# Grouping two key blocks in an attention loop, and loading projection weights with a cast instead of from a staged copy

### What does this kernel compute?

```python
xn = layernorm(layernorm(x)) * gamma
q, k, v = xn @ Wq, *split(xn @ Wkv)
q = rotary(q) * 64 ** -0.5
k = rotary(k)
kt = einsum('bhnd,hde->bhne', k, W_bilinear)
sim = einsum('bhid,bhjd->bhij', q, kt)
x = x + (softmax(sim) @ v) @ Wo
ln = layernorm(x)
w, idx = top_k(ln @ Wg.T + bg, 2)
y_e = relu(ln @ W1[e].T + b1[e]) @ W2[e].T + b2[e]
out = x + sum_e(comb[:, e] * y_e)
```

### What was edited?

The scratch tensors and the six casting transfers at the start go; each weight load reads the f32 weights and casts on the way, on GpSimd's queue in place of SyncE's. In the score pass the 16 blocks are taken two at a time, with all four score matmuls of two blocks first, then the four output matmuls of the two blocks before, and then the two exponentials.

```diff
-    kpre = dt("kpre", [2, 128, 4096], BF16).ap()
-    vpre = dt("vpre", [2, 128, 4096], BF16).ap()
-    qpre = dt("qpre", [2, 128, 4096], BF16).ap()
...
-        pre_done = None
-        for half in range(2):
-            for nm, dstp, col0, wsrc in (("k", kpre, 0, wkv), ("v", vpre, D, wkv),
-                                         ("q", qpre, 0, wq)):
-                pre_done = P.dma("pre", "gsdma", ... , serialize=True)
-        P.labels["predone"] = P.labels[pre_done]
...
                 def wload(which, half):
                     sbuf = a_wstg[half]
-                    srcp = {"k": kpre, "v": vpre, "q": qpre}[which][half]
-                    l_w = P.dma(f"ws{half}", "sync", dma(sbuf[:, 0:4 * D], srcp),
-                                waits=[wstg_free[half], "predone"])
+                    r0 = half * 512
+                    if which == "k":
+                        src = wkv[r0:r0 + 512, 0:D]
+                    elif which == "v":
+                        src = wkv[r0:r0 + 512, D:2 * D]
+                    else:
+                        src = wq[r0:r0 + 512, 0:D]
+                    src = src.rearrange("(c p) f -> p c f", p=128)
+                    dst = sbuf.rearrange("p (c f) -> p c f", f=D)
+                    l_w = P.dma(f"ws{half}", "gsdma", dma(dst, src),
+                                waits=[wstg_free[half]])
...
-                    for js in range(16):
-                        emit_sims(js)
-                        emit_exps(js)
-                        if js >= 1:
-                            emit_avs(js - 1)
+                    for p in range(8):
+                        emit_sims(2 * p)
+                        emit_sims(2 * p + 1)
+                        if p >= 1:
+                            emit_avs(2 * p - 2)
+                            emit_avs(2 * p - 1)
+                        emit_exps(2 * p)
+                        emit_exps(2 * p + 1)
+                    emit_avs(14)
                     emit_avs(15)
```

### Where does the old version spend its time?

One profiled execution on the slowest core, in us unless ns is written; L12 is line 12 of the kernel. 1 busy time (PEld: TensorE's weight loads), 2 busy tenths in 40 slices (PEclk: granted clock), 3 DMA queues, 4 the chain that ended last, 5 costly groups with the idle time before them and its releaser, 6 DMA issues. The chain is left out here.

```text
span 4946.6 us, 41844 instructions; the slowest of 8 cores (4936.1 to 4946.6 us)
## 1 busy us (share of the span) xinstructions
PE 3584.9 (72%) x15474; PEld 1328.1 (27%) x15474; DVE 971.4 (20%) x1750; ACT 1629.0 (33%) x1747; POOL 16.3 (0%) x32
## 2 busy tenths in 40 slices
PE   1554437777775434777777661799999999999999
PEld 0111101111111111111111121344444444444444
DVE  1333351111112344111111434111110011100111
ACT  0111105777773110577777201111112211122111
POOL 0000000000000000000000000000000000000000
PEclk9777657888887666788888675899999999999999
DMA  5111100000001110000000060003113030303031
GB/s 98 47 64 68 60 0 0 1 1 1 1 1 64 55 56 38 0 1 1 1 1 1 0 140 13 1 5 64 35 35 56 13 68 1 69 1 68 13 82 43
DMA packets 22474, 156.30 MB, mean 32 GB/s; under 512 B 2924, under 2 KB 3053, under 8 KB 14982
## 3 DMA queue, kind: packets, MB, share of 16 engines
q0 software_dynamic: 6000, 75.86, 8.7%
q1 hardware_dynamic: 16278, 77.77, 4.3%
HBM read 221.03 MB, written 14.68 MB: 48 GB/s over the span
## 5 line engine op out<-in xcount | busy, mean ns | idle before, releaser
L673 ACT ACTIVATE arena<-PB,arena 128x1024 bf16<-128x1024 f32 x1024 | 1101.5, 1111 | 426.1 <-PE PB L664 418.3
L693 PE MATMUL PB<-arena 128*128 128x512 bf16 x2048 | 702.1, 428 | 299.7 <-ACT arena L673 272.4
L1038 PE MATMUL PB<-arena 128*128 128x512 bf16 x4096 | 894.0, 379 | 30.3 <-ACT arena L1019 28.8
L1012 PE MATMUL PB<-arena 128*128 128x512 bf16 x4096 | 892.1, 380 | 0.0
L1019 ACT ACTIVATE arena<-PB,arena 128x512 bf16<-128x512 f32 x512 | 351.7, 687 | 1443.7 <-PE PB L1012 1443.7
L1038 PEld LDWEIGHTS PB<-arena 128*128 128x128 bf16 x4096 | 396.2, 98 | 520.8 <-issue 51.5
L1012 PEld LDWEIGHTS PB<-arena 128*128 128x128 bf16 x4096 | 401.0, 98 | 485.4 <-issue 5.2
L1054 DVE SCALAR_TENSOR_TENSOR arena<-PB,arena 128x512 f32<-128x512 f32 x256 | 192.3, 751 | 1628.4 <-PE PB L1038 1410.1
L664 PE MATMUL PB<-arena 64*128 64x512 bf16 x2048 | 441.9, 440 | 0.0
L693 PEld LDWEIGHTS PB<-arena 128*128 128x128 bf16 x2048 | 138.0, 100 | 644.0 <-issue 642.6
L709 DVE COPY arena<-PB 1x512 f32<-1x512 f32 x64 | 44.1, 689 | 1341.0 <-PE PB L693 1341.0
(11 more groups left out here) (132 smaller groups left out, 1304.4 us busy)
## 6 DMA issues: line engine op xcount, KB each, us to landing
arena<-w1t POOLq DMA_DIRECT2D x8, 4096.0 KB, 26.5
arena<-w2t POOLq DMA_DIRECT2D x8, 4096.0 KB, 26.3
arena<-x_roll SPq DMA_DIRECT2D x48, 512.0 KB, 4.7
arena<-kpre SPq DMA_DIRECT2D x16, 1024.0 KB, 7.8
arena<-vpre SPq DMA_DIRECT2D x16, 1024.0 KB, 4.9
arena<-qpre SPq DMA_DIRECT2D x8, 1024.0 KB, 4.9
out<-arena SPq DMA_DIRECT2D x16, 512.0 KB, 2.6
kpre<-wkv POOLq DMA_DIRECT2D x2, 1024.0 KB, 10.9
```

Source lines behind the costliest of these rows:

```text
L673: l_exp = P.op("scalar", (lambda par, pr: lambda e: e.activation(out=a_pt2[par], in_=PB[:, par * 1024:(par + 1) * 1024], func=AF.Exp, bias ...
L693: e.matmul(pb[ob][0:128, :], a_v[:, js * VTW + h * (DH + 1): js * VTW + h * (DH + 1) + 128], pt, start=(js == 0), stop=(js == 15)))(
L1012: e.matmul(pb[b], f_w1[:, d * HID + hf * 128: d * HID + (hf + 1) * 128], f_ln2T[:, d * OWN + tc * 512: d * OWN + (tc + 1) * 512], start=(d ...
L1038: last = e.matmul(pb[b], f_hT[:, hf * 512 + m4 * 128: hf * 512 + (m4 + 1) * 128], f_w2[:, hf * D + oh * 512: hf * D + (oh + 1) * 512], sta ...
```

### How fast was the old version?

| what | value |
|---|---|
| median of 2 runs | 4950.67 us |
| the profiled execution's own time | 4948.33 us |
| its span (slowest core) | 4946.6 us |
| TensorE busy in the span | 3584.9 us (72%) |
| ScalarE busy in the span | 1629.0 us (33%) |
| VectorE busy in the span | 971.4 us (20%) |
| exponentials, L673 (x1024) | 1101.5 us busy, 426.1 us idle before them |
| output matmuls, L693 (x2048) | 702.1 us busy |
| score matmuls, L664 (x2048) | 441.9 us busy |
| granted TensorE clock, whole span | 0.849 |
| granted TensorE clock, 1000 to 1400 us (score pass) | 0.86 |
| granted TensorE clock, 115 to 400 us (projection) | 0.73 |
| granted TensorE clock, 3100 to 4946 us (experts) | 0.99 |

### Did it help?

New time over old: 1.1204, so slower.

The changed kernel is slower: 1.1204 times the time before, 95% interval 1.1189 to 1.1218. The profiled executions took 5545.73 us against 4948.33 us, with spans of 5543.9 and 4946.6 us on the slowest core: 597.3 us more. Some executions, of both kernels and of the experiments, were disturbed (the cores of one die at a lower clock); ratios leave them out, and the times given here are of undisturbed ones.

What follows compares the result with a forecast made beforehand. The prediction took the attention loop as bound by TensorE at the lower clock and ScalarE at the upper; 4950 - 62 (staging) + 400 to 680 (loop gaps), 550 likeliest, gives 5440 us, range 5280 to 5580.

Steps and rivals of the forecast that it cites:

- The ring: Attention inner loop: odd score pair waits for odd exponential, output pair behind it; 448 gaps, 1.9 us lower clock, 1.3 upper.
- The clock: Score passes: TensorE may lose the upper level where it had it; about 1.7 us a gap, near 680 us in all.
- The sum: Whole kernel: 4950 - 62 + 400 to 680 us, with 550 likeliest for the loop, gives 5440 us.
- TensorE's busy share: Attention inner loop: falls to 60 to 75%, and the clock may then lose the upper level.
- The staging: Kernel start: removing it gives back 62 us once, from last setup operation (22.7 us) to first projection load (84.7 us).
- The casting loads: Later weight loads: some 11 us in place of 5 to 8, under half sweeps of over 12 us; counted as nothing.
- The strongest way to the other side: Attention loop: back-to-back pairs keep upper clock, gap about 0.4 us, time about 4920 us; within 2% 0.04, faster 0.03.

### Why was the prediction right?

The kernel went from 4948.3 to 5545.7 us in the profiled executions, 1.1204 times (interval 1.1189 to 1.1218). The forecast was 5440 us, range 5280 to 5580. The main cause is the loop's new order on TensorE: in front of every second exponential stand a score pair and an output pair (the two score matmuls and the two output matmuls of one block) that nothing covers, and in this order TensorE stayed at its lower clock nearly throughout the score passes. ScalarE's idle time before the exponentials rose by 669.0 us; with the loop order put back alone (the new weight loads kept) it was 427.8 us, against 426.1 before the change and 1095.1 after it, and the kernel took 4900.7 us.

**The ring: right.** The prediction said that the score pair of an odd block has to wait for the exponential of the odd block before it, whose PSUM banks it overwrites; that the output pair of an even block stands behind it in TensorE's order; and that the next exponential overwrites the probability buffer which that output pair reads. The count was forecast as 7 gaps in each of 64 rounds, 448, and the trace shows 448 waits for an output matmul. They were estimated at 1.9 us at the lower clock and 1.3 us at the upper; the traces show 1.82 us at the lower clock and 1.17 us at the upper, the latter in 13 gaps of the changed kernel (one of them 1.29) and in most of them once filler matmuls raised the clock. Two runs show that the ring is what costs. With four probability buffers in place of two, and TensorE's order unchanged, ten exponentials ran without a gap and the kernel took 4758.4 us. With the two buffers kept and the even output pair moved ahead of the odd score pair, the gap was 0.17 us and the kernel took 4870.7 and 4913.7 us. Either way of opening the ring is enough; neither the grouping by twos nor the bank wait costs by itself.

**The clock: the mis-sized term.** The sum took 400 us (clock up throughout) to 680 us (upper level lost where it had been) for the loop and set 550 as likeliest. The score passes grew by 652.7 us, near the end with the clock lost. Some 611 us of that are the 448 gaps; the other 42 us are longer waits at the starts of the 64 rounds (4.49 us each in place of 3.84), which the sum left out. So the 680 us were a little high for the gaps themselves, and the two errors in part cancel. The granted clock was 0.51 over the first score pass, where it had been 0.86. Adding matmuls whose result nobody reads to the changed loop raised it to 0.95 and gave back about 309 us, at 5233 and 5240 us. So the loss has two halves: about 310 us of clock, and about 335 us (from the 4900.7 and 4902.0 us with the old loop to 5233 and 5240) of exposed matmuls at mostly upper clock; the split is rough, since the old loop ran at 0.86 and the filled one at 0.95. The likeliest value assumed that part of the score pass would hold the upper level; the trace shows it at the lower one nearly throughout (435 of the 448 gaps are the lower clock's 1.82 us, and the mean is 1.80).

**TensorE's busy share: wrong in form.** The argument for losing the clock was that TensorE's busy share would fall to 60 to 75%. It did not fall: 589 us of 800 busy after (74%), 579 of 800 before (72%). That 74% lies inside the forecast figure is luck. The matmuls last longer at the lower level, so fewer are done (1688 against 2367) in much the same busy time. What changed is how often the clock rises. At the lower clock the old loop runs output pair and score pair with no recorded rest, and some blocks into the round the clock rises: here the score pair goes from 0.61 to 0.39 us (kernel before: start us, us, engine, line, operation; L664 is the score matmul, L693 the output matmul).

```profile
1325.43 0.61 PE L664 MATMUL PB<-arena 64*128 64x512 bf16 x2
1325.98 0.65 PE L693 MATMUL PB<-arena 128*128 128x512 bf16 x2
1326.56 0.39 PE L664 MATMUL PB<-arena 64*128 64x512 bf16 x2
```

The new loop rests 0.50 and 0.40 us in every 3.94 us, and in most rounds the clock does not rise. That these rests hold it down was not shown: in one round the changed kernel did reach the upper level and kept it for six gaps, with longer rests (the section on the hardware has the row). The Trainium skill says in "TensorE: Matmul & The Clock Gate", section "Loop structure matters more than you think", that the loop nest determines whether matmuls stay at the high clock; this case's traces agree, with 0.86 and 0.51 for the same matmuls in two orders.

**The staging: right, a little high.** The forecast was 62 us, the stretch between the last setup operation and the first load of the projection. The load was issued 61.6 us earlier, but the first normalization had to wait longer for the first rows of x, 12.9 us from the first issue in place of 7.5, with two weight loads now under way beside them; so the first projection matmul came 56.2 us earlier, the first exponential 57.3 us. With the old loop the kernel gained about 49 us in all. The casting loads were counted at nothing, and that is nearly so: in the median they land in 10.3 to 10.8 us where the staged copies took 4.9 to 7.8, and from the first projection matmul to the first exponential the time is the same (637.4 us before, 636.3 after). Between the two score passes, where the second projection lies, the kernel lost some us: 484.3 in place of 478.4.

**The strongest way to the other side did not come.** It supposed that the two pairs issued back to back hold the upper clock and that the gap shrinks to 0.4 us. Issued so, the pairs left TensorE at its lower clock in most rounds; and even at the upper clock the gap is 1.17 us, since a score pair, an output pair and the waits between are all in it.

### What carries over to other kernels?

When a software pipeline over two engines is regrouped, follow each buffer once round: who must be done before it is overwritten, and what stands ahead of that operation in its own engine's order. A group of two steps on two buffers has no slack left; either give the group its own buffers (four here, 4758.4 us) or place each reader ahead of the next writer's wait (0.17 us gap here). Price the gap at both clock levels, and do not count on the level that the old order had: here the order of the same matmuls decided between 0.86 and 0.51.

### What did the runs show of the hardware?

The same useful work in the same order sat at different clock levels. First the changed kernel (1300 to 1324 us; start:end length, busy us and count of TensorE, its weight loads, VectorE, ScalarE and GpSimd, then granted clock, DMA share, GB/s):

```profile
1300.00:1324.00 24.00, 18.62 (x50) 4.24 (x48) 0.00 (x0) 13.07 (x13) 0.00 (x0) 0.50 0.00 1
```

Then the changed kernel again, in a round in which the clock had risen:

```profile
2530.00:2549.00 19.00, 10.40 (x48) 3.25 (x46) 0.00 (x0) 12.40 (x12) 0.00 (x0) 1.00 0.00 0
```

And the one with filler matmuls (1310 to 1330 us):

```profile
1310.16:1330.00 19.84, 14.45 (x74) 5.42 (x73) 0.00 (x0) 12.81 (x13) 0.00 (x0) 0.98 0.00 0
```

TensorE is recorded busy 78% of the time at 0.50, 55% at 1.00 and 73% at 0.98, so the busy share of the page cannot be read as a forecast of the clock: at the lower level the same work makes the engine look busier.

Nor do the rests of a period tell the level. The changed kernel rested 0.40 and 0.50 us in each 3.94 us at the lower level; in its round at the upper level it rested 0.61 and 0.92 us in each 3.29 us, kept that level to the end of the round, and was back at the lower one in the round after (score pair 0.61 us at 2554 us). The filled kernel rested 0.29 and 0.71 us in each 3.29 us at the upper level. In somewhat under half of its rounds the first gap was still the lower clock's 1.82 us (1310.16 us), and the later ones were 1.17. What lets the clock rise within a round, in which the fillers help and the changed order does not, these runs leave open.

At the lower clock the output matmuls' weight loads (PEld, one ahead of each matmul) follow one another 0.43 us apart:

```profile
1302.90 0.15 PEld L687 LDWEIGHTS PB<-arena 128*128 128x128 bf16 x1 [0.27 <-issue]
1303.33 0.15 PEld L687 LDWEIGHTS PB<-arena 128*128 128x128 bf16 x1 [0.28 <-issue]
```

The Trainium skill, "TensorE: Matmul & The Clock Gate", section "Back-to-back issue gap", gives for the spacing of matmuls by themselves at this level about the number of columns divided by 1.2 GHz, which makes an estimate of 427 ns for 512 columns; the trace agrees.
